# Image loads in 16 pieces over 64 rows, and the ring of x rows filled by a GpSimd copy, in a group-norm attention kernel

**Profiler page.** The page is one execution under the profiler, slowest core; times in us unless marked ns, Lnnn a source line. Parts: engine busy times, 40 slices in busy tenths (PEclk is TensorE's granted clock), DMA queues, the critical chain, the costliest instruction groups (busy, mean ns, idle before and its releaser), DMA issues.

```text
span 4365.9 us, 144522 instructions
## 1 busy us (share of the span) xinstructions
PE 3961.3 (91%) x44133; PEld 3009.3 (69%) x44133; DVE 3673.0 (84%) x7138; ACT 3037.9 (70%) x8193; POOL 1781.8 (41%) x2065
## 2 busy tenths in 40 slices
PE   4898989989899898998989989899898988989998
PEld 3676767667676676766767667676676766767776
DVE  6896978879788797987979879798797987979987
ACT  3676767667676676766767667677676766767776
POOL 1443434434344343443434434344343433434444
PEclk9999999999999999999999999999999999999999
DMA  7999999999999999999999999999999999999999
GB/s 190 221 206 241 210 227 220 187 241 210 227 219 189 241 210 231 216 189 240 209 234 216 185 243 210 229 216 190 245 210 231 220 194 235 209 242 210 202 209 196
DMA packets 2508947, 944.11 MB, mean 216 GB/s; under 512 B 2180544, under 2 KB 2443072, under 8 KB 2508608
## 3 DMA queue, kind: packets, MB, share of 16 engines
q1 hardware_dynamic: 2384768, 814.22, 90.3%
q10 hardware_dynamic: 123840, 125.83, 9.1%
HBM read 134.42 MB, written 134.22 MB: 62 GB/s over the span
## 4 chain that ended last, share of the span: by engine, by line
PE 55%; DMA 13%; issue 12%; DVE 9%; SPq 7%; POOL 1%; ACT 1%; DVEq 1%; POOLq 0%; ACTq 0%
PE s_bank L297 15%; PE qk_bank L275 15%; PE o_bank L313 12%; DMA pt_hi<-p_hi 12%; PE v_bank L285 7%; PE xt_bank L267 4%; DVE neg_max L427 3%; SPq L227 3%; SPq L231 3%; PE v_bank L282 2%; DVE v_lo L440 1%; POOL p_hi L598 1%; DVE o_norm L453 1%; DVE bn L458 1%; DMA pt_lo<-p_lo 1%
## 5 line engine op out<-in xcount | busy, mean ns | idle before, releaser
L607 POOL TENSOR_TENSOR y_ring<-image,o_norm 128x256 f32<-128x256 f32 x1024 | 742.6, 725 | 2268.0 <-DVE o_norm L453 2268.0
L392 ACT ACTIVATE prob<-s_bank,neg_max 128x256 f32<-128x256 f32 x4096 | 1612.7, 492 | 69.8 <-issue 60.8
L373 ACT ACTIVATE qk<-qk_bank,b_in 128x256 f32<-128x256 f32 x2048 | 859.1, 471 | 950.8 <-PE qk_bank L275 949.5
L427 DVE TENSOR_REDUCE neg_max<-s_bank 128x2 f32<-128x512 f32 x2048 | 1313.2, 684 | 63.8 <-PE s_bank L297 62.8
L297 PE MATMUL s_bank<-qk 64*128 64x256 f32 x8192 | 1221.2, 418 | 45.5 <-issue 44.7
L434 DVE SCALAR_TENSOR_TENSOR p_lo<-prob,p_hi 128x1024 f16<-128x1024 f32 x1024 | 1239.5, 1210 | 4.9 <-POOL p_hi L598 1.4
L598 POOL TENSOR_SCALAR p_hi<-prob 128x1024 f16<-128x1024 f32 x1024 | 1068.6, 1044 | 312.4 <-DMA pt_hi<-p_hi 238.7
L275 PE MATMUL qk_bank<-xc,w_norm 128*128 128x256 f32 x4096 | 1190.1, 414 | 0.0
L313 PE MATMUL o_bank<-v_hi,pt_lo 128*128 128x65 f16 x8192 | 868.2, 195 | 282.0 <-DMA pt_hi<-p_hi 226.3
L275 PEld LDWEIGHTS qk_bank<-xc,w_norm 128*128 128x128 f32 x4096 | 714.1, 194 | 413.6 <-issue 342.9
L313 PEld LDWEIGHTS o_bank<-v_hi,pt_lo 128*128 128x128 f16 x8192 | 767.3, 99 | 304.1 <-DMA pt_hi<-p_hi 235.4
(11 more groups left out here) (71 smaller groups left out, 1922.8 us busy)
## 6 DMA issues: line engine op xcount, KB each, us to landing
x_ring<-image SPq DMA_DIRECT2D x512, 256.0 KB, 2.6
out_dram<-y_ring SPq DMA_DIRECT2D x512, 256.0 KB, 2.4
image<-in_x_dram ACTq DMA_DIRECT2D x60, 2048.0 KB, 9.6
pt_hi<-p_hi SPq DMA_TRANSPOSE x1024, 3.3
pt_lo<-p_lo SPq DMA_TRANSPOSE x1024, 3.2
image<-in_x_dram SPq DMA_DIRECT2D x4, 2048.0 KB, 16.5
w_in<-in_L_conv_W_qkv_dram SPq DMA_DIRECT2D x1, 192.0 KB, 2.4
b_in<-in_L_conv_b_qkv_dram SPq DMA_DIRECT2D x3, 0.5 KB, 2.1
```

Source lines behind the costliest of these rows:

```text
L373: ins = act.activation(qk[:, v % 2, t, :], qk_bank[:, t * TOK:(t + 1) * TOK], ACT.Identity, bias=b_in[:, t:t + 1])
L392: ins = act.activation(prob[:, m, c:c + TOK], s_bank[m][h][:, a * TOK:(a + 1) * TOK], ACT.Exp, bias=neg_max[:, m, h, a:a + 1])
L427: dve.tensor_reduce(neg_max[:, m, h, :], s_bank[m][h][:, :].rearrange("p (a k) -> p a k", a=J), AX.X, ALU.max, negate=True).then_inc(max_d ...
L607: pool.tensor_tensor(y_ring[:, m, :], image[:, par, bass.ds(row, 1), :].rearrange("p a c -> p (a c)"), o_norm[:, v % 2, :, :].rearrange("p ...
```

**Starting point.**

- time, median of 3 runs: 4365.6 us (4364.17 to 4367.62)
- profiled execution: 4368.04 us, span 4365.9 us, granted TensorE clock 0.963
- TensorE busy: 3961.3 us (91%)
- VectorE busy: 3673.0 us (84%)
- ScalarE busy: 3037.9 us (70%)
- GpSimd busy: 1781.8 us (41%)
- DMA: 944.11 MB, mean 216 GB/s
- x ring, by the sync queue: 512 issues of 256 KB, 2.6 us from issue to landing
- image loads, by the scalar queue: 60 issues of 2048 KB, 9.6 us from issue to landing
- pt_hi, pt_lo (DMA transposes): 1,024 issues each, 3.3 and 3.2 us to landing

**Reference program.**

```python
def _L0_conv_ref(x, W_qkv, b_qkv):
    B, G, L, C = x.shape
    H = 2
    c = C // H
    scale = C ** 0.5
    qkv = jnp.einsum('bglc,dc->bgld', x, W_qkv) + b_qkv
    qkv = qkv.reshape(B, G, L, 3, H, c).transpose(3, 0, 1, 4, 2, 5)
    q, k, v = (qkv[0], qkv[1], qkv[2])
    score = jnp.einsum('bghlc,bghmc->bghlm', q, k) / scale
    score = jax.nn.softmax(score, axis=-1)
    out = jnp.einsum('bghlm,bghmc->bghlc', score, v)
    return out.transpose(0, 1, 3, 2, 4).reshape(B, G, L, C)

def _gn(v, G=32, eps=1e-5):
    B_, H_, W_, C_ = v.shape
    g = v.reshape(B_, H_, W_, G, C_ // G)
    m = jnp.mean(g, axis=(1, 2, 4), keepdims=True)
    s = jnp.var(g, axis=(1, 2, 4), keepdims=True)
    return ((g - m) / jnp.sqrt(s + eps)).reshape(v.shape)

x = x + _L0_conv_ref(_gn(x), W_qkv, b_qkv)
```

**Modification.** The four 16-row loads of an image become 16 loads of 4 rows. They are issued by the scalar queue at the first step of every group of four rows, 20 rows behind the row being worked on: rows of the image after next go into the buffer whose rows were finished, over the whole of the image. In the first image 11 of the 16 pieces are issued in its first eight steps. The DMA that filled the x ring is replaced by a GpSimd copy of one row, between the final add of the row four behind and the scaling of `p_hi`. The semaphore of the ring counts rows instead of DMA completions, and the last three images are written out instead of the last one.

```diff
--- before.py
+++ after.py
@@ -35,11 +35,12 @@
     STATS_FROM = ROWS - FINISH - GROUPS
     assert STATS_FROM % UNROLL == 0 and FINISH % UNROLL == 0
     X_AHEAD = 2
-    MEASURE, LOAD = "measure", "load"
+    MEASURE = "measure"
     LOADS = 4
     LB = ROWS // LOADS
     SETTLE = UNROLL
-    assert SETTLE + LOADS * UNROLL <= STATS_FROM
+    LAG = STATS_FROM
+    CHUNKS = ROWS // UNROLL
     QK, PAIR = HEADS * J * TOK, HEADS * J * J

     x_img = x.rearrange("n r (p j) c -> n p r (j c)", j=J)
@@ -103,7 +104,7 @@

         first_in = [sem(f"first_in{i}") for i in range(LOADS)]
         loaded = [sem(f"loaded{i}") for i in range(2)]
-        ring_in = [sem(f"ring_in{i}") for i in range(2)]
+        ring_in = sem("ring_in")
         stored = [sem(f"stored{i}") for i in range(2)]
         hi_in = [sem(f"hi_in{i}") for i in range(2)]
         lo_in = [sem(f"lo_in{i}") for i in range(2)]
@@ -154,9 +155,13 @@

             eng.wait_ge(what, count).then_inc(waited, 1)

-        def schedule(eng, order, share=None):
-
-            def step(base, first_row, u, par, row=None, what=None):
+        def schedule(eng, order, share=None, bring=None):
+            def step(base, first_row, u, par, row=None, what=None, coming=None):
                 def run(lead, stage, *head):
                     v = u + lead
                     if isinstance(base, int) and not 0 <= base + v <= LAST:
@@ -171,55 +176,53 @@
                     if what is not None and (place == MEASURE) == (what[0] == MEASURE):
                         share(base, u, par, what, place)

+                if coming is not None and u == 0 and bring is not None:
+                    bring(base, *coming)
                 order(run, next_image)

             def run_image(img, par, first, last):
+                final = isinstance(img, int) and img + 2 >= IMAGES
                 g = img * ROWS
                 start = SETTLE
                 if first:
                     start = 2 * UNROLL
                     for i in range(-2 * UNROLL, start):
-                        step(i // UNROLL * UNROLL, i // UNROLL * UNROLL, i % UNROLL, par, None,
-                             (LOAD, img + 1, 0) if i == UNROLL else None)
+                        if bring is not None and i >= 0:
+                            for c in range(i, CHUNKS - LAG // UNROLL, start):
+                                bring(None, 1, 1, c * UNROLL)
+                        step(i // UNROLL * UNROLL, i // UNROLL * UNROLL, i % UNROLL, par, None, None,
+                             (1, 1, ROWS - LAG + i) if i >= 0 else None)
                 else:
                     for i in range(SETTLE):
-                        step(g + i // UNROLL * UNROLL, 0, i % UNROLL, par, i)
+                        step(g + i // UNROLL * UNROLL, 0, i % UNROLL, par, i, None,
+                             None if last else (img + 1, 1 - par, ROWS - LAG + i))
                 with eng.Fori(0, (STATS_FROM - start) // UNROLL) as t:
                     for u in range(UNROLL):
-                        step(t * UNROLL + g + start, t * UNROLL + start, u, par, None,
-                             (LOAD, img + 1, t + (start - SETTLE) // UNROLL) if u == 0 and not last else None)
+                        step(t * UNROLL + g + start, t * UNROLL + start, u, par, None, None,
+                             None if last else (img + 1, 1 - par, t * UNROLL + (ROWS - LAG + start), first))
                 with eng.Fori(0, GROUPS // UNROLL) as t:
                     for u in range(UNROLL):
                         step(t * UNROLL + g + STATS_FROM, t * UNROLL + STATS_FROM, u, par, None,
-                             None if last else (MEASURE, img + 1, t * UNROLL + u))
+                             None if last else (MEASURE, img + 1, t * UNROLL + u),
+                             None if final else (img + 2, par, t * UNROLL + (STATS_FROM - LAG)))
                 for i in range(FINISH):
                     row = ROWS - FINISH + i
                     step(g + row // UNROLL * UNROLL, 0, row % UNROLL, par, row,
-                         None if last else ("finish", img + 1, i))
+                         None if last else ("finish", img + 1, i), None if final else (img + 2, par, row - LAG))
                 if last:
                     for i in range(2 * UNROLL):
                         step(g + ROWS + i // UNROLL * UNROLL, 0, i % UNROLL, par, ROWS + i)

             run_image(0, 0, True, False)
-            with eng.Fori(0, IMAGES // 2 - 1) as q:
+            with eng.Fori(0, IMAGES // 2 - 2) as q:
                 for s in range(2):
                     run_image(q * 2 + (1 + s), 1 - s, False, False)
-            run_image(IMAGES - 1, (IMAGES - 1) % 2, False, True)
+            for img in range(IMAGES - 3, IMAGES):
+                run_image(img, img % 2, False, img == IMAGES - 1)


         @block.sync
         def _(sp):
-            def refill(base, v, at):
-                par, row = at
-                if v % 2:
-                    return
-                k = v % 4 // 2
-                if known_below(base, 2 - v):
-                    sp.wait_ge(first_in[0], 16)
-                if not known_below(base, 4 - v):
-                    sp.wait_ge(xt_done, base + (v - 2))
-                sp.dma_start(x_ring[:, 2 * k:2 * k + 2, :], image[:, par, bass.ds(row, 2), :]).then_inc(ring_in[k], 16)
-
             def transpose_high(base, v, at):
                 if not known_below(base, 4 - v):
                     wait_apart(sp, pv_done, base + (v - 3))
@@ -247,7 +250,6 @@

             def order(run, next_image):
                 run(-2, transpose_low)
-                run(+5, refill)
                 run(-6, store)
                 run(-1, transpose_high)

@@ -260,7 +262,7 @@
         def _(pe):
             def x_transpose(base, v, at):
                 m = v % 4
-                pe.wait_ge(ring_in[m // 2], base * 4 + 16 * (v // 4 + 1))
+                pe.wait_ge(ring_in, base + (v + 1))
                 if not known_below(base, 1 - v):
                     pe.wait_ge(xc_done, base + v)
                 for j in range(J):
@@ -397,13 +399,7 @@
             act.wait_ge(setup_dve, 16)

             def share(base, u, par, what, place):
-                if what[0] == LOAD:
-                    part = what[2]
-                    if not isinstance(what[1], int) or what[1] > 1:
-                        act.wait_ge(y_done, (what[1] - 1) * ROWS)
-                    rows = bass.ds(part * LB, LB)
-                    act.dma_start(image[:, 1 - par, rows, :], x_img[what[1], :, rows, :]).then_inc(loaded[1 - par], 16)
-                elif what[0] == "finish" and what[2] == FINISH - X_AHEAD:
+                if what[0] == "finish" and what[2] == FINISH - X_AHEAD:
                     act.wait_ge(stat_step, (what[1] + 1) * STAT_STEPS)

             def order(run, next_image):
@@ -414,7 +410,13 @@
                 run(+1, qk_copy)
                 run(0, v_high)

-            schedule(act, order, share)
+            def bring(base, img, par, row, free=False):
+                if not (free or base is None or known_below(base, LAG)):
+                    act.wait_ge(y_done, base - (LAG - UNROLL))
+                rows = bass.ds(row, UNROLL)
+                act.dma_start(image[:, par, rows, :], x_img[img, :, rows, :]).then_inc(loaded[par], 16)
+            schedule(act, order, share, bring)


         @block.vector
@@ -561,8 +563,8 @@
             def share(base, u, par, what, place):
                 if what[0] == MEASURE:
                     if u == 0:
-                        dve.wait_ge(loaded[1 - par], (what[1] - 1 + par) * (8 * LOADS)
-                                    + (1 - par) * (16 * LOADS))
+                        dve.wait_ge(loaded[1 - par], (what[1] - 1 + par) * (8 * CHUNKS)
+                                    + (1 - par) * (16 * CHUNKS))
                     measure(what[2], 1 - par)
                 elif what[0] == "finish":
                     ops = STAT_OPS_AT.get(what[2], ())
@@ -598,6 +600,13 @@
                 pool.tensor_scalar(p_hi[:, v % 2, :], prob[:, v % 2, :], P_SCALE, 1.0, ALU.mult,
                                    ALU.mult).then_inc(phi_done, 1)

+            def refill(base, v, at):
+                par, row = at
+                if not known_below(base, 4 - v):
+                    wait_apart(pool, xt_done, base + (v - 3))
+                pool.tensor_copy(x_ring[:, v % 4, :],
+                                 image[:, par, bass.ds(row, 1), :].rearrange("p a c -> p (a c)")).then_inc(ring_in, 1)
             def finish(base, v, at):
                 par, row = at
                 m = v % 4
@@ -618,8 +627,11 @@
                 pool.memset(v_lo[:, m, :, :, HC:HC + 1], 0.0).then_inc(const_done, 1)
             pool.memset(half_ones[:, :], 2.0 / P).then_inc(const_done, 1)

+            pool.wait_ge(first_in[0], 16)
             def order(run, next_image):
                 run(-4, finish)
+                run(+5, refill)
```

(1 more changed line is left out.)

**After the run.** The edit saved 3.2% of the run time.

| | before | after |
|---|---|---|
| median time | 4364.9 us | 4226.5 us (4217.97 to 4228.29) |
| ratio, 95% interval | | 0.9682 (0.9664 to 0.9701) |

The kernel is 138 us, or 3.2%, faster. Lines of the page after: the busy time of the engines, the chain of work that ended last by engine and by line (part 4), and two kinds of DMA issue with their size and time to landing (part 6).

A forecast was written before the change was run, and what follows sets the result against it. It took steady rows of about 3.76 us, shared by TensorE, VectorE and GpSimd, plus transpose stalls during the 2 MB loads, as the bound. 4366 - 324 (stalls, slow clock) + 113 (copy) = 4155 us, range 4030 to 4300 us.

The forecast's parts named there:

- The gain: Image parts with four 2 MB loads: 264 us of TensorE's transpose waits and 60 us of slow clock taken back, -324 us.
- 60 us of slow clock: Behind the transpose stalls, where the granted clock falls to 0.90 around one burst: 60 us taken back, an estimate.
- a piece of 512 KB is absorbed whole: Loads beside transposes: a 2 MB load cost 4.4 us of waiting, roughly 5 us absorbed, so a piece should cost none.
- The cost: GpSimd copy between y add and p_hi: cycle becomes 3.87 us, 0.11 above the row, +113 us over 1,024 rows.
- The handovers between the engines: Cycle p_lo, o_norm, y add, p_hi, next p_lo: 3.42 us read, about 3.52 with a handover, before the copy.
- the single 3.76 us: Steady row, p_lo to the next p_lo, shared by TensorE, VectorE and GpSimd: about 3.76 us, the cycle's comparison.
- The sum: Whole kernel: 4366 - 324 + 113 = 4155 us, range 4030 to 4300 us.
- The rival: GpSimd copy takes 0.73 us, cycle 4.25 us, costing 500 us, time near 4540 us; chance of slower 0.10.

**Why the forecast direction held and its terms were off.**

**Main cause.** The change does two opposite things, and the difference is the 138 us. Spreading the loads and taking the copies that fill the ring of x rows off the DMA queues, both together, removes TensorE's stalls on the transposed probabilities: with the GpSimd copy moved out of the way, behind the scaling of `p_hi`, the changed kernel takes 4065.5 us, 298 us less than before. Putting the copy between the final add (the y add) and that scaling, as the change does, gives 161 us of that back (4226.5 us), because there it lengthens a cycle that VectorE and GpSimd go through in every row.

**The gain, forecast as 324 us (264 us of TensorE's waits for DMA transposes and 60 us of slow clock).** The size was close: 298 us with the copy out of the cycle. TensorE's waits for `pt_lo` fell from 38.0 to 3.4 us and those for `pt_hi` from 226.3 us to none, and the granted clock rose from 0.963 to 0.992 over the execution; the 60 us of clock were not measured by themselves. With two clock levels, 1.2 and 2.4 GHz, those means are, as an estimate, some 320 us at the lower level before and 70 us after; how much of that lengthened rows no run shows.

**Why it came, forecast as "a piece of 512 KB is absorbed whole", read from its size.** This step failed as it was argued. With the pieces alone, the ring still filled by DMA, the kernel took 4297.5 us: 68 us gained. There the sync queue issues four transposes of about 1.25 us, a store and a ring copy in every two rows, 6.8 us of 7.4, and a transpose beside a piece in flight took 2.26 us; there is little left to catch up with. Without the ring copies on the queue a transpose beside a piece took 2.33 us, just as long, and TensorE waited only 6.4 us in all for `pt_lo`. Moving only the ring's issue to the scalar queue gave 95 us (4202.4 us), and dropping the ring's DMAs, with the GpSimd copy behind `p_hi`, another 137 us (4065.5 us). The ring copies alone are not the cause either: with the GpSimd copy in its place and the four 2 MB bursts the kernel took 4477.5 us, the steps with the bursts 99.8 us per image against 102.3, and TensorE's waits for the transposes only fell from 264 to 183 us. Less the 161 us for the copy's place, that is, as an estimate, a gain of about 49 us (the bursts with the copy moved out of the way were not run); so the two parts by themselves give 68 and about 49 us, and most of the 298 us comes only with both. The smaller loads need the room that the ring copies leave. The prediction named both but priced only the size of the loads, so that its 324 us came close is in part luck. The Trainium skill, "DMA: Bandwidth & Descriptors", section "Queues, rings and completion order", says that the sync and the scalar queue each own one ring on each of the same 16 DMA engines, which take turns between the rings packet by packet. The trace agrees so far: with a load of the scalar queue in flight, a transpose of the sync queue took 2.26 us to issue instead of 1.25.

**The cost, forecast as 113 us (a cycle of VectorE's `p_lo` and `o_norm` and GpSimd's y add, copy and `p_hi` of 3.87 us, against rows of 3.76 us, in each of 1,024 rows).** The mechanism was right, the size too small: 161 us by the place of the copy, with a cycle of 4.04 us in the steady rows shown and 3.99 us in the mean of the measuring steps. Four terms were off. The copy moves `p_hi` by 0.37 us (0.40 us busy), forecast 0.35. The handovers between the engines are 0.19 us (`o_norm` to y add) and 0.15 us (`p_hi` to `p_lo`), where the forecast had about 0.18 us for both: in the kernel before, `p_lo` was not waiting for `p_hi`, so its rows did not show what that handover takes. The rows to compare with were 3.71 us in the median of the measuring steps, not the single 3.76 us that was read. These three make the cycle 0.33 us longer than the row, 338 us over 1,024 rows. The fourth term goes the other way: not every row pays that. By the copy's place a step grew in the mean by 0.16 us in the first 20 steps of an image, 0.18 us in the 32 measuring steps and 0.11 us in the last twelve, so that errors of opposite sign kept the forecast within 48 us of the cost.

**The sum.** 26 us less gain and 48 us more cost are 74 us; the measured time lies 71.5 us above the 4155 us that were forecast, inside the range of 4030 to 4300 us.

**The rival, a copy as slow as the y add (0.73 us) and a time of 4540 us.** The copy took 0.40 us, close to the 0.35 us estimated from `p_hi`'s 1.04 us for four times the elements. It reads one operand where the y add reads two; no run shows that this is why it is faster.

**What to carry to other kernels.**

An engine with idle time in every row (GpSimd waited 1.85 us before the y add in the rows of the kernel before) can still be the limit: write down the cycle through it, and put new work behind the step that the next engine waits for, not ahead of it; moving this copy by one line was worth 161 us. When a large transfer stalls a stream of small DMAs, look at how full the issuing queue is in time, row by row, before counting on smaller pieces: here they helped only as far as the queue could catch up between them. Where a change has two halves, run each alone: here the smaller loads alone gave -68 us, the GpSimd copy alone +112 us, and both together -138 us.

**What the hardware showed that was not expected.**

A transpose on the sync queue takes about 1.25 us to issue in quiet rows, and more beside a load on the other queue: 2.26 us beside a piece of 512 KB with the ring copies in place. Two transposes of the kernel before, from the sync queue's timeline, and the 2 MB load that the scalar queue issued ahead of each (start, length):

```profile
...
1152.31 4.41 SPq L231 DMA_TRANSPOSE pt_lo<-p_lo  x1
...
1172.71 5.11 SPq L231 DMA_TRANSPOSE pt_lo<-p_lo  x1
...
1146.56 0.42 ACTq L405 DMA_DIRECT2D image<-in_x_dram  x1
...
1168.86 0.44 ACTq L405 DMA_DIRECT2D image<-in_x_dram  x1
...
```

These issues take 4.41 and 5.11 us. So in these traces a load is felt as a longer issue, which holds up all that stands behind it in the queue, and not only as a later landing.

GpSimd's copy lengthened VectorE's `p_lo` where the two overlapped: 1.37 us against 1.25 us, with the copy behind `p_hi`, depending on whether `p_lo` began 0.11 us or 0.22 us into the 0.40 us copy. The Trainium skill, "GPSIMD Engine Reference", section "Specifications", says that GpSimd shares its SBUF interfaces with VectorE and contends with VectorE instructions that have two SBUF inputs; `p_lo` has two (`prob` and `p_hi`), and the trace agrees.
